# Transposing the keys of a gated cross-attention block with VectorE instead of TensorE, from a second load in 32 by 32 squares

### Which function is being tuned?

```python
q = einsum('bsd,od->bso', layernorm(x), W) + b            # x: 64 x 256 x 256, W: 256 x 256
logits = einsum('bqd,bkd->bqk', q, ctx) + (1 - mask) * -1e9   # ctx: 64 x 77 x 256
x = x + tanh(g_xattn) * einsum('bqk,bkd->bqd', softmax(logits), ctx)
x = x + tanh(g_ffn) * einsum('bsi,oi->bso', layernorm(x), sign(weight))
```

### Which lines change?

Squares of the context are loaded a second time, by four more DMAs for each pair: DMA i brings the columns 64i to 64i+63 of 160 consecutive rows (the 154 keys of the pair and six rows more) onto partitions 32i to 32i+31, in runs of 64 floats (256 bytes). One VectorE instruction for each pair, at the end of an odd slot, transposes all squares of 32 x 32 in it (128 partitions, 320 elements each) and writes the operand `ctx_t` in SBUF. Feature 2p+c then stands on partition p, so W and its bias are loaded in that order as well, `(p c)` for `(c p)`. `ctx_t` and `ctx_sq` have two buffers. The pairs 0, 2 and 62 are still transposed by TensorE and copied by ScalarE; the other 29 pairs (4 to 60) are not. The semaphores `ctx_psum` and `ctx_done` become four: `keys_psum`, `keys_done`, `m_psum`, `m_done`.

```diff
+    ctx_cols = ctx.rearrange("b k (i e) -> i (b k) e", i=G)
+    wq_rows = w_q.rearrange("(p c) i -> p c i", c=C)
...
-        ctx_t = sb("ctx_t", [P, C, 2, K])
+        ctx_sq = sb("ctx_sq", [P, 2, H, B, C])
+        ctx_t = sb("ctx_t", [P, 2, C, H * B])
...
+        def squares(t0, n):
+
+            return not isinstance(t0, int) or 4 <= t0 + n < NB - 2
...
+            def load_squares(t0, n):
+
+                h = n // 2 % 2
+                for i in range(G):
+                    keys = ctx_cols[i][bass.ds((t0 + n) * K, H * B)].rearrange("(h s) e -> s h e", s=B)
+                    sp.dma_start(ctx_sq[i * B:(i + 1) * B, h].rearrange("p h r c -> p h (r c)"),
+                                 keys).then_inc(sq_loaded[h], DMA)
...
                     load_ctx(t0, r + 4)
                     load_mask(t0, r + 4)
+                    if squares(t0, r + 4):
+                        at_least(sp, keys_done, t + 2)
+                        load_squares(t0, r + 4)
...
-                if r % 2 == 0 and exists(t0, r + 2):
-                    keys_step(2 * t + 5)
+                if r % 2 == 0 and exists(t0, r + 2) and not squares(t0, r + 2):
+                    keys_step((r // 2 + 1) % 2, 2 if t == 0 else 3)
...
+                if r % 2 == 1 and exists(t0, r + 3) and squares(t0, r + 3):
+                    h = (r + 3) // 2 % 2
+                    dve.wait_ge(sq_loaded[h], sq_landed(t0, r + 3))
+                    dve.wait_ge(m_psum, t + 2)
+                    dve.transpose(ctx_t[:, h].rearrange("p c (h s) -> p h c s", s=B), ctx_sq[:, h].rearrange("p h r c -> p h c r")).then_inc(keys_done, 2)
...
+            def m_step(c, pair, keys, count):
+
+                pe.wait_ge(keys_done, keys)
+                at_least(pe, m_done, count - 1)
                 for o in range(C):
-                    ins = pe.matmul(ctx_ps[:, 0:2 * K], wq_c[:, o, c * P:(c + 1) * P],
-                                    ctx_t[:, o].rearrange("p b k -> p (b k)"),
+                    ins = pe.matmul(ctx_ps[:, 0:2 * K], wq_c[:, o, c * P:(c + 1) * P], ctx_t[:, pair, o, 0:2 * K],
                                     start=(o == 0), stop=(o == C - 1))
...
-                if r % 2 == 0 and exists(t0, r + 2) and not begins:
+                if r % 2 == 0 and exists(t0, r + 2) and not squares(t0, r + 2) and not begins:
                     pair_keys(t0, r)
```

More of the change, by code:

```diff
@@ L13 @@
 P = 128
+B = 32
 N = 8
@@ L48, in flamingo_block @@
     ctx_keys = ctx.rearrange("b k d -> k b d")
+    G = P // B
+    H = -(-2 * K // B)
+    ctx_cols = ctx.rearrange("b k (i e) -> i (b k) e", i=G)
+    wq_rows = w_q.rearrange("(p c) i -> p c i", c=C)
     with ExitStack() as stack:
@@ L166, in flamingo_block @@
         y_last_done = sem("y_last_done")
-        ctx_psum = sem("ctx_psum")
-        ctx_done = sem("ctx_done")
+        sq_loaded = [sem(f"sq_loaded{h}") for h in range(2)]
+        keys_psum = sem("keys_psum")
+        keys_done = sem("keys_done")
+        m_psum = sem("m_psum")
+        m_done = sem("m_done")
         def at_least(eng, s, value):
@@ L180, in landed, with sq_landed @@
             return t0 * (DMA // ring) + DMA * (n // ring + 1)
+        def squares(t0, n):
+            return not isinstance(t0, int) or 4 <= t0 + n < NB - 2
+        def sq_landed(t0, n):
+            return t0 * (G * DMA // 4) + G * DMA * (n // 4)
         def exists(t0, n):
@@ L341, in scale_rows, with keys_step @@
                                bias=shift1[:, n % R, j:j + 1]).then_inc(xs_done, 1)
[L343 to L347, removed]
+            def keys_step(pair, count):
+                act.wait_ge(keys_psum, count)
+                act.activation(ctx_t[:, pair, :, 0:2 * K], ctx_ps[:, 0:C * 2 * K].rearrange("p (c k) -> p c k", c=C),
+                               ACT.Copy).then_inc(keys_done, 2)
             def m_step(c, pair, count):
-                act.wait_ge(ctx_psum, count)
+                act.wait_ge(m_psum, count)
                 act.activation(m_sb[:, c, 2 * pair:2 * pair + 2],
                                ctx_ps[:, 0:2 * K].rearrange("p (b k) -> p b k", b=2),
[L354 to L359, removed]
+                               ACT.Copy, scale=-ROOT).then_inc(m_done, 1)
+            act.dma_start(wq_raw[:], wq_rows).then_inc(wq_loaded, DMA)
+            act.dma_start(bq_col[:], b_q.rearrange("(p c) -> p c", c=C)).then_inc(bq_loaded, DMA)
             act.dma_start(wf_raw[:], w_ffn.rearrange("(c p) i -> p c i", c=C)).then_inc(wf_loaded, DMA)
@@ L362, in _ @@
             act.dma_start(g_raw[:, 1:2], g_ffn.partition_broadcast(P)).then_inc(gates_loaded, DMA)
-            keys_step(1)
-            m_step(0, 0, 2)
+            keys_step(0, 1)
+            m_step(0, 0, 1)
             def ffn_weights():
@@ L380, in _ @@
             transposed_x(0, 0)
-            m_step(1, 0, 4)
+            m_step(1, 0, 2)
             for j in range(T):
@@ L420, in slot @@
                 if r % 2 == 0 and exists(t0, r + 2):
-                    m_step(0, (r // 2 + 1) % 2, 2 * t + 6)
+                    m_step(0, (r // 2 + 1) % 2, t + 3)
                 if r % 2 == 1 and exists(t0, r + 1):
-                    m_step(1, (r // 2 + 1) % 2, 2 * t + 6)
+                    m_step(1, (r // 2 + 1) % 2, t + 3)
                 if exists(t0, r + 1):
@@ L553, in _, with keys_step @@
         def _(pe):
-            def keys_step(n, count):
-                at_least(pe, ctx_done, count - 1)
+            def keys_step(n):
                 for c in range(C):
@@ L560, in keys_step @@
                         ins = pe.transpose(ctx_ps[:, at:at + K],
[L561 to L566, removed]
+                                           ctx_v[:, n + b].rearrange("k (p c) -> k c p", c=C)[:, c],
+                                           ident[0:K, 0:K])
+                ins.then_inc(keys_psum, 1)
+            def m_step(c, pair, keys, count):
+                pe.wait_ge(keys_done, keys)
+                at_least(pe, m_done, count - 1)
                 for o in range(C):
-                    ins = pe.matmul(ctx_ps[:, 0:2 * K], wq_c[:, o, c * P:(c + 1) * P],
-                                    ctx_t[:, o].rearrange("p b k -> p (b k)"),
+                    ins = pe.matmul(ctx_ps[:, 0:2 * K], wq_c[:, o, c * P:(c + 1) * P], ctx_t[:, pair, o, 0:2 * K],
                                     start=(o == 0), stop=(o == C - 1))
-                ins.then_inc(ctx_psum, c + 1)
+                ins.then_inc(m_psum, 1)
             def warm_up(n):
@@ L580, in _ @@
             pe.wait_ge(ctx_loaded[0], DMA)
-            keys_step(0, 1)
+            keys_step(0)
             warm_up(6)
             pe.wait_ge(wq_ready, 1)
-            m_step(0, 1)
+            m_step(0, 0, 2, 1)
             def ffn_weights():
@@ L605, in _ @@
             transpose_x(0, 0)
-            m_step(1, 2)
+            m_step(1, 0, 2, 2)
             def pair_keys(t0, r):
                 pe.wait_ge(ctx_loaded[(r + 2) % N // 2], landed(t0, r + 2))
-                keys_step((r + 2) % N, 2 * (t0 + r) + 5)
+                pe.wait_ge(m_done, t0 + r + 2)
+                keys_step((r + 2) % N)
             def slot(t0, r):
@@ L626, in slot @@
                     if r % 2 == 0:
-                        pe.wait_ge(ctx_done, 2 * t + 4)
+                        pe.wait_ge(m_done, t + 2)
                     at_least(pe, logits_done, t)
@@ L658, in slot @@
                 if r % 2 == 0 and exists(t0, r + 2):
-                    m_step(0, 2 * t + 5)
+                    m_step(0, (r // 2 + 1) % 2, t + 4, t + 3)
                 if r % 2 == 1 and exists(t0, r + 1):
-                    m_step(1, 2 * t + 4)
+                    m_step(1, (r // 2 + 1) % 2, t + 3, t + 3)
                 if exists(t0, r + 1):
```

### Where does the old version spend its time?

The page is one execution under the profiler, slowest core; times in us unless marked ns, Lnnn a source line. Parts: engine busy times, 40 slices in busy tenths (PEclk is TensorE's granted clock), DMA queues, the critical chain, the costliest instruction groups (busy, mean ns, idle before and its releaser), DMA issues.

```text
span 295.9 us, 9253 instructions
## 1 busy us (share of the span) xinstructions
PE 285.6 (97%) x2338; PEld 275.4 (93%) x2338; DVE 250.6 (85%) x785; ACT 253.9 (86%) x738; POOL 214.1 (72%) x585
## 2 busy tenths in 40 slices
PE   7799999999999999999999999999999999999982
PEld 6599999999999999999999999999999999999972
DVE  3578988988898898889889888988988898898883
ACT  2689999999999998999999999999989999999841
POOL 2667777778777777877777787777778777777543
PEclk9999999999999999999999999999999999999998
DMA  6933445554544555454445545544654544441112
GB/s 192 281 90 115 149 143 154 188 167 145 161 153 142 159 184 168 137 167 154 141 156 184 171 140 160 153 143 155 184 172 138 167 151 143 154 151 71 73 56 88
DMA packets 33538, 44.39 MB, mean 150 GB/s; under 512 B 3504, under 2 KB 17136, under 8 KB 33520
## 3 DMA queue, kind: packets, MB, share of 16 engines
q1 hardware_dynamic: 32416, 43.66, 46.3%
q10 hardware_dynamic: 1104, 0.53, 0.6%
HBM read 27.40 MB, written 16.78 MB: 149 GB/s over the span
## 4 chain that ended last, share of the span: by engine, by line
PE 91%; DMA 3%; POOL 2%; DVE 1%; issue 1%; ACT 1%; SPq 1%; POOLq 0%; ACTq 0%
PE ffn_ps L673 20%; PE pv_ps L655 18%; PE l_ps L636 16%; PE ctx_ps L568 11%; PE x1t_ps L642 9%; PE xt_ps L601 9%; PE pt_ps L619 5%; PE ctx_ps L560 3%; DMA x_in<-in_x_dram 3%; POOL rstd L275 1%; POOL y L313 0%; DVE x_lo L529 0%; DVE c L518 0%; ACT ffn_scaled L402 0%; POOLq L50 0%
## 5 line engine op out<-in xcount | busy, mean ns | idle before, releaser
L275 POOL TENSOR_TENSOR rstd<-ve,minus_half 128x2 f32<-128x2 f32 x128 | 89.0, 695 | 10.0
L636 PE MATMUL l_ps<-m_sb,x_t 128*128 128x77 f32 x512 | 78.8, 257 | 0.9 <-ACT m_sb L352 0.5
L636 PEld LDWEIGHTS l_ps<-m_sb,x_t 128*128 128x128 f32 x512 | 74.6, 191 | 1.4 <-ACT x_t L378 1.3
L339 ACT ACTIVATE xs<-x_in,shift,rstd 128x256 f32<-128x256 f32 x126 | 74.6, 593 | 1.0 <-POOL shift L286 1.0
L642 PE MATMUL x1t_ps<-ident,x 128*128 128x128 f32 x256 | 68.8, 273 | 0.0
L655 PE MATMUL pv_ps<-ctx_v,p_t 77*128 77x256 f32 x256 | 66.1, 380 | 0.0
L673 PE MATMUL ffn_ps<-wf_t,x_hi 128*128 128x256 f32 x256 | 56.5, 301 | 2.5 <-DVE x_lo L529 2.4
L537 DVE SCALAR_TENSOR_TENSOR x<-pv_ps,c,x_in 128x256 f32<-128x256 f32 x128 | 55.3, 472 | 0.0
L414 ACT ACTIVATE prob<-neg_l,neg_max 128x77 f32<-128x77 f32 x128 | 44.6, 351 | 10.1 <-DVE neg_max L521 10.1
L313 POOL TENSOR_TENSOR y<-ffn_scaled,x 128x256 f32<-128x256 f32 x64 | 46.3, 724 | 9.2 <-ACT ffn_scaled L402 9.2
L529 DVE TENSOR_TENSOR x_lo<-x1t_ps,x_hi 128x512 fp32r<-128x512 f32 x64 | 43.9, 686 | 9.6 <-ACT x_hi L409 9.6
(11 more groups left out here) (49 smaller groups left out, 477.8 us busy)
## 6 DMA issues: line engine op xcount, KB each, us to landing
x_in<-in_x_dram SPq DMA_DIRECT2D x64, 256.0 KB, 2.7
out_dram<-y SPq DMA_DIRECT2D x64, 256.0 KB, 2.1
ctx_v<-in_ctx_dram SPq DMA_DIRECT2D x32, 154.0 KB
mask_in<-in_mask_BxSxS_ik_dram SPq DMA_DIRECT2D x32, 154.0 KB, 3.1
wq_raw<-in_L_xattn_W_dram ACTq DMA_DIRECT2D x1, 256.0 KB, 4.2
wf_raw<-in_L_ffn_weight_dram ACTq DMA_DIRECT2D x1, 256.0 KB, 5.6
bq_col<-in_L_xattn_b_dram ACTq DMA_DIRECT2D x1, 1.0 KB, 4.5
g_raw<-in_g_xattn_dram ACTq DMA_DIRECT2D x1, 0.5 KB, 6.2
```

Source lines behind the costliest of these rows:

```text
L275: pool.tensor_tensor(res[:, i], ve[:, i], minus_half[:], ALU.pow).then_inc(res_done, 1)
L339: act.activation(xs[:, n % 2, j], x_in[:, n % N, j], ACT.Identity, scale=rstd1[:, n % R, j:j + 1], bias=shift1[:, n % R, j:j + 1]).then_in ...
L636: ins = pe.matmul(l_ps[:, j * K:(j + 1) * K], x_t[:, r % 2, c, j * P:(j + 1) * P], m_sb[:, c, r % R], start=(c == 0), stop=(c == C - 1))
```

### What were the times without the change?

| | |
|---|---|
| median of 3 runs | 298.14 us (297.14 to 298.19) |
| the profiled execution: its own time | 297.72 us |
| its span in the profile | 295.9 us |
| busy in the span | PE 97%, PEld 93%, ACT 86%, DVE 85%, POOL 72% |
| DMA | 33538 packets, 44.39 MB, mean 150 GB/s |
| granted TensorE clock | 0.996 of full speed |

### Did it help?

Run time went down by 2.9%.

The changed kernel takes 289.04 us (median of 4 runs, 288.59 to 289.57), the kernel before 298.08 in the same session (297.14 to 298.19). The ratio is 0.9705 (95% interval 0.9689 to 0.9721), so 9.0 us less. The profiled execution is the slowest of the four, 289.57 us. Here and in the experiments the ratios leave out executions more than 1.5% above the fastest of their kernel, which concerns one each of e4, e5 and e7; the medians are over all.

A forecast was written before the change was run, and what follows sets the result against it. TensorE's instruction stream was taken as the bound. Its 9.3 us saved, all other terms 0, gave 297.72 - 9.3 = 288.4 us for the profiled execution; the median, 0.42 above that, 288.8, range 287.6 to 297.8.

The forecast's parts named there:

- The likeliest case (A): Whole kernel: TensorE sets the pace and the full gain arrives, 288.8 us; chance 0.54.
- TensorE, 29 x 0.32 = 9.3 us: TensorE's even slots: 29 pairs lose four key transposes at 0.32 us a pair, 9.3 us saved if nothing else holds TensorE.
- ScalarE, 0 on the path: ScalarE loses 29 key copies of 0.417 us, 12.1 us of busy time, with gain and loss on the path 0.
- VectorE, 0.52 long and a push of 0.44: End of the odd slot: each new 128 x 320 transpose takes about 0.52 us and delays VectorE's next instruction by 0.44.
- Two or four passes: VectorE's transpose made slower: two passes 0.81 us long, push 0.73; four 1.38 long, push 1.30, a slower-kernel rival, chance 0.04.
- `c` 0.14 ahead of GpSimd, room up to a push of 0.58: VectorE's even slot: two-column product `c` starts 0.14 us before GpSimd's `y` and runs unheld, up to a push of 0.58.
- Case B: Even slot: GpSimd's `y` still comes first, `c` is held, TensorE waits 0.27 to 0.32 us; 297 us, chance 0.25.
- SP, 0.41 an issue: SP's queue: four more DMA issues per pair at 0.41 us each end before the store is due, cost 0.
- DMA, 26 to 68 ns a packet: DMA engines: 18560 added packets at 26 to 68 ns, 1.0 to 2.7 us per pair on half-idle engines, cost 0.
- The new layout, 0 within 0.2: Start of the kernel: loading W and the bias in the new order costs 0, within 0.2 us.

The follow-up runs named there:

- e4: Changed kernel without the squares' loads, VectorE's transposes and TensorE's for the 29 pairs, which use stale keys: 291.75 us, ratio 0.9789 to the kernel before.
- e5: Changed kernel's layout and semaphores, but TensorE and ScalarE transpose the keys of all 32 pairs and no squares are loaded: 302.34 us, ratio 1.0167.
- e7: Changed kernel with an extra VectorE transpose of one block of 32 columns per pair, into an unread tile: 289.37 us, ratio 0.9708.
- e10: The changed kernel again, unaltered, as yardstick beside later runs: 288.05 us, ratio 0.9699 to the kernel before.
- e12: Changed kernel with a two-column ScalarE copy before its first wait for TensorE, so the function table loads earlier: 288.26 us, ratio 0.969.
- e8: Changed kernel with an extra VectorE transpose of five blocks of 32 columns per pair, into an unread tile: 295.8 us, ratio 0.9944.
- e1: Changed kernel with each of VectorE's 29 transposes done twice, the first into an unread tile: 297.48 us, ratio 1.002 to the kernel before.
- e2: Changed kernel with VectorE's transposes done twice and the attention gate that `c` reads moved from SBUF to PSUM: 288.97 us, ratio 0.9721.
- e6: As e5, plus all squares' loads and VectorE's transposes, into a tile that nobody reads: 301.46 us, ratio 1.0147 to the kernel before.

### Why was the prediction right, point by point?

The likeliest case (A) came true: 289.04 us, forecast 288.8, in a range of 287.6 to 297.8. The mechanism was right. That the number came within 0.3 us is in part luck: the same kernel had 288.05 in e10, and several small terms that the prediction didn't have cancel each other.

- **TensorE, 29 x 0.32 = 9.3 us.** First to last shrank by 9.6. By the slots: a pair went from 8.62 to 8.26, 29 x 0.36 = 10.4; less 0.6 in six slots at the loop's turn (0.08 in four, 0.12 and 0.18), less 0.14 in pair 62, makes 9.7. Of the 0.36 the key transposes are the predicted 0.32; 0.04 come from slots of 4.13 instead of 4.15, and the prediction knew neither this gain nor the two losses, which take back most of it. The start took some of it back: the profiled execution reached its first feed-forward 1.4 late (23.4 against 22.0) and so has a span of 287.8 where 286.6 was predicted; in e10 it came at 21.9, and the span is 286.2. Of the 1.5 between these two, 0.45 is the later first context and 1.1 the lower clock.
- **ScalarE, 0 on the path.** Right: its busy share of the steady part is as before, and TensorE waits for it there no more than it did. At the start it wasn't 0: the table load came 3 us later and held the first keys, 0.6 us by e12 and e10.
- **VectorE, 0.52 long and a push of 0.44.** It took 0.494 and pushed 0.41. The smaller ones took 0.19 us for 32 elements (e7) and 0.33 for 160 (e8), so 1.0 ns per element on top of 0.16 us. Two or four passes are excluded. The estimate from the figure of the Trainium skill, "VectorE: DVE Perf Modes", section The three transpose paths, had been 0.48.
- **`c` 0.14 ahead of GpSimd, room up to a push of 0.58.** It was 0.17 ahead; a push of 0.51 kept the gain and one of 0.65 lost most of it, so the edge lies between. `x_lo` had 0.20 to spare, 0.21 was predicted. This was the step on which all hung, and e1 with e2 shows its mechanism.
- **Case B's price.** 297 if `c` comes second: e1 gave 297.48, with TensorE waiting 0.30 (predicted 0.27 to 0.32).
- **SP, 0.41 an issue.** 0.46, so 0.2 us more per pair, and the store wasn't late.
- **DMA, 26 to 68 ns a packet.** Too high, the lower bound included: it came from a queue whose packets are larger. q1's time went from 46.3% of 295.9 us on 16 engines to 55.3% of 287.8, so 355 us for 20416 more packets, 17 ns each (18560 of 256 bytes, and 16 very small ones for each of the 116 DMAs). The share is 0.60 where 0.55 to 0.73 was predicted. It costs nothing, as e6 shows.
- **The new layout, 0 within 0.2.** The prediction meant the start; it gave the pairs 0, 2 and 62 no cost either. The slower weight loads cost 0.14 in pair 62, and little only because TensorE kept just three pairs: on all pairs they make first to last 3.2 us longer (e5).

### What carries over to other kernels?

The gain of work moved off the bounding engine is read from the distance between neighbouring slots, 0.32 us a pair, not from the busy time of the removed instructions, which was 0.83 with their weight loads. Whether it arrives is a matter of who is first at a shared resource, so give the margin its number (0.14 us) and test it: an instruction added to push by a known amount finds the edge, and one operand in PSUM shows whether the lock is the cause. Where margin is short and PSUM has two free columns, that operand belongs there; here it carried a transpose twice as long at full gain (e2).

### What did the runs show of the hardware that was not expected?

- A weight load of TensorE that reads every second fp32 element takes 216 ns (median, e5), one of adjacent elements 144 (mean, before), for 77 x 128.
- With one operand in PSUM, VectorE's two-column product runs in 0.15 us beside GpSimd's `y` (e2); with both in SBUF it takes up to 0.70 when it comes second (e8).
- The packets of the second load, nearly all of 256 bytes, cost about 17 ns of a DMA engine each.
- A load of ScalarE's function table can end up behind the first wait on a semaphore: it started at 3.14 in e12 and at 6.30 in the changed kernel. It cost 0.6 us of the start, and in three of seven traces the granted clock fell after TensorE's wait of 1.30 us for it.
- Slots at the loop's turn take 4.21 us against 4.13 after the change, where before it was 4.18 against 4.15. After the change the 0.08 stand at the first matmul of the logits. Why is open.
- Identical matmuls took 277 to 282 ns in kernels with differently placed tiles, 0.02 us a slot or about 1 us in all, as much as a small optimization brings. The cause isn't settled.
